# Two mixtures of experts in a six-part decoder: block offsets read one at a time without bounds instructions, and VectorE's steps for the shared experts moved into the next batch's routing chain

## The edit

The four-at-a-time reads (`read_at`) go. Each block's offset is read by a single load that emits no bounds instructions: on TensorE and VectorE at the end of the unit ahead of or at the block's first use, on SyncE just ahead of the block's DMA. In the second mixture VectorE's eight steps for a batch's shared experts become a generator that is advanced one step after every sixth link of the next batch's chain (up to the link PICKS_MADE); the last batch's steps follow its chain. ScalarE computes the next batch's scores ahead of the shared experts' SiLUs instead of behind them.

```diff
@@ -1355,6 +1355,7 @@
             act.activation(SG[:, :], PS[:, GATE_BANK, :], ACT.Silu).then_inc(shared_silu, 1)
 
     def shared_dve(dve, g):
+
         for x in range(2):
             n = 2 * g + x
             for c in range(SHARED):
@@ -1363,9 +1364,11 @@
                 dve.wait_ge(shared_up, m + 1)
                 after(dve, shared_ready, n)
                 dve.tensor_tensor(out=SH[:, c, :], in0=PS[:, UP_BANK, :], in1=SG[:, :], op=ALU.mult).then_inc(shared_h, 1)
+                yield
             dve.wait_ge(shared_ready, n + 1)
             xs = st.X[:, 4 * n:4 * n + 4, :].rearrange("p t d -> p (t d)")
             dve.tensor_tensor(out=xs, in0=PS[:, SUM_BANK, :], in1=xs, op=ALU.add).then_inc(shared_added, 1)
+            yield
 
     def count_pe(pe):
         pe.wait_ge(picked, LINKS * BATCHES)
@@ -1425,13 +1428,13 @@
     def batch_dve(dve, g, bank):
 
         done, first, T = [0], batches[g][0], batches[g][1]
-        PAUSES = (3, 9, 15, PICKS_MADE, PICKS_MADE + 7, PICKS_MADE + 11)
+        PAUSES = (3, 9, 15, PICKS_MADE, PICKS_MADE + 7, PICKS_MADE + 11) if beside else range(6, PICKS_MADE, 6)
 
         def link(ins):
             done[0] += 1
             ins.then_inc(picked, 1)
             dve.wait_ge(picked, LINKS * g + done[0])
-            if beside and done[0] in PAUSES:
+            if done[0] in PAUSES:
                 yield
 
         def pick(left_v, hit_v, chosen_v, n, width, add, tops):
@@ -1689,21 +1692,14 @@
     def exists(b):
         return 0 <= b < NB
 
-    AT_ONCE = 4
-
-    def read_at(at, engine, table, b, last):
-
-        if b % AT_ONCE == 0 and exists(b):
-            values = nc.values_load_multi_w_load_instructions(table[0:1, b:b + AT_ONCE], engines=[engine],
-                                                              min_val=0, max_val=last)[1]
-            at.update(zip(range(b, b + AT_ONCE), values))
-
-    def load_sp(sp, b, at):
+    def load_sp(sp, b):
         i, x = divmod(b, BODY)
         c = x % FLIGHT
         after(sp, block_loaded[c], 16 * (2 * i + x // FLIGHT))
         after(sp, target_ready, b - XS_RING + 1)
         after(sp, y_copied if gated else weighed, b - XS_RING + 1)
+        at = nc.values_load(row_at[0:1, b:b + 1], engines=[mybir.EngineType.SP], min_val=0, max_val=SPARE + (E - 1) * 128,
+                            skip_runtime_bounds_check_because="a region's first row plus 128 times the block's number in it")
         sp.dma_start(XS[:, x % XS_RING, :], rows_dram[bass.ds(at, 128), :]).then_inc(block_loaded[c], 16)
 
     def turn_x_pe(pe, b):
@@ -1711,6 +1707,10 @@
         pe.wait_ge(block_loaded[x % FLIGHT], 16 * (2 * i + x // FLIGHT + 1))
         after(pe, x_copied, b - 1)
         pe.transpose(PS[:, XT_BANK + x % 2, 0:128], XS[:, x % XS_RING, 0:DIM], st.ident[:, :]).then_inc(x_turned, 1)
+
+    def expert_at(engine, table, b, step):
+        return nc.values_load(table[0:1, b:b + 1], engines=[engine], min_val=0, max_val=(E - 1) * step,
+                              skip_runtime_bounds_check_because="a count of E - 1 comparisons, times the step")
 
     def gate_up_pe(pe, b, at):
         x = b % BODY
@@ -1860,15 +1860,13 @@
                 rank_pe(eng, g, RANK_BANK)
                 if g + 1 < BATCHES:
                     batch_pe(eng, g + 1)
-                if gated:
-                    shared_pe(eng, g)
+                shared_pe(eng, g)
         count_pe(eng)
         eng.wait_ge(tables, TABLES)
         eng.wait_ge(w_loaded, 16 * len(w.parts))
 
-        at = {}
+        at = {0: expert_at(mybir.EngineType.PE, weights_at, 0, STRIDE)}
         for u in range(NB + DOWN):
-            read_at(at, mybir.EngineType.PE, weights_at, u, (E - 1) * STRIDE)
             if exists(u):
                 turn_x_pe(eng, u)
             if exists(u - TURN_H):
@@ -1877,19 +1875,21 @@
                 down_pe(eng, u - DOWN, at.pop(u - DOWN))
             if exists(u - GU):
                 gate_up_pe(eng, u - GU, at[u - GU])
+            if u > 0 and exists(u):
+                at[u] = expert_at(mybir.EngineType.PE, weights_at, u, STRIDE)
 
     def act(eng):
         if not beside:
             eng.wait_ge(st.ln_steps, scales_count)
             rows_act(eng, 0)
             turned_act(eng, 0)
+            score_act(eng, 0)
             for g in range(BATCHES):
-                score_act(eng, g)
                 if g + 1 < BATCHES:
                     rows_act(eng, g + 1)
                     turned_act(eng, g + 1)
-                if gated:
-                    shared_act(eng, g)
+                    score_act(eng, g + 1)
+                shared_act(eng, g)
 
         for u in range(NB + DOWN):
             if gated and exists(u - DOWN):
@@ -1912,10 +1912,11 @@
         if not beside:
             start_dve(eng)
             for g in range(BATCHES):
+                steps = shared_dve(eng, g - 1) if g > 0 else iter(())
                 for _ in batch_dve(eng, g, (LOGIT_BANK, RANK_BANK)):
-                    pass
-                if gated:
-                    shared_dve(eng, g)
+                    next(steps, None)
+            for _ in shared_dve(eng, BATCHES - 1):
+                pass
         tables_dve(eng)
         if not gated:
             eng.wait_ge(bias_loaded, 32)
@@ -1932,8 +1933,8 @@
                     gated_dve(eng, u - GU)
                 else:
                     bias_dve(eng, u - GU, at[u - GU])
-            if not gated:
-                read_at(at, mybir.EngineType.DVE, bias_at, u, (E - 1) * 384)
+            if exists(u) and not gated:
+                at[u] = expert_at(mybir.EngineType.DVE, bias_at, u, 384)
         for m in range(GROUPS):
             combine_dve(eng, m)
         if out_dram is None:
@@ -1983,10 +1984,8 @@
             eng.wait_ge(scattered[c], 16 * K * sum(n for _, n in batches[c::ROWS_RING]))
         eng.wait_ge(tables, TABLES)
 
-        at = {}
         for b in range(NB):
-            read_at(at, mybir.EngineType.SP, row_at, b, SPARE + (E - 1) * 128)
-            load_sp(eng, b, at.pop(b))
+            load_sp(eng, b)
         for c in range(FLIGHT):
             eng.wait_ge(block_stored[c], 16 * NB // FLIGHT)
         for m in range(GROUPS):
```

## The program it belongs to

```python
def _L1_ffn_ref(hidden_states, gate_w, gate_bias, gate_proj, up_proj, down_proj, shared_gate_w, shared_up_w, shared_down_w):
    E, K, G, TG, NS, H, I = 16, 4, 4, 2, 2, 128, 176
    ...
    scores = jax.nn.sigmoid(logits)
    sfc = scores + gate_bias[None, :]
    grp = sfc.reshape(T, G, E // G)
    top2, _ = jax.lax.top_k(grp, 2)
    _, gidx = jax.lax.top_k(top2.sum(-1), TG)
    ...
    _, topk_idx = jax.lax.top_k(tmp, K)
    topk_w = topk_w / (topk_w.sum(-1, keepdims=True) + 1e-20)
    ...
    y = jnp.einsum('tei,ehi,te->th', act, down_proj, combine_w)
    y = y + jax.nn.silu(x @ shared_gate_w.T) * (x @ shared_up_w.T) @ shared_down_w.T
```

## The kernel as it stood

| what | value |
|---|---|
| time, median of 3 | 3443.82 us (3439.39 to 3446.66) |
| the profiled execution's own time | 3444.95 us, span 3443.2 us |
| granted TensorE clock, mean | 0.922 |
| busy: PE / DVE / ACT / POOL | 2879.4 / 2349.3 / 1831.0 / 1603.7 us |
| first mixture, block loop: first to last start of a block's turn (136 blocks) | 1511.4 to 1747.6 us |
| second mixture, routing: first to last scatter's start (256 scatters) | 2579.5 to 2941.4 us |
| in it, 2600 to 2920 us | DVE busy 191.50, POOL busy 218.14 in 225 instructions, PE 182.91 |
| second mixture, block loop: first to last start of a block's turn (272 blocks) | 2949.8 to 3375.6 us |
| in it, 2960 to 3375 us | PE busy 380.71, POOL 254.85 in 265, ACT 224.82, DVE 205.46; clock 1.00 |

### Profiler output for the unedited kernel

One profiled execution on the slowest core, in us unless ns is written; L12 is line 12 of the kernel. 1 busy time (PEld: TensorE's weight loads), 2 busy tenths in 40 slices (PEclk: granted clock), 3 DMA queues, 4 the chain that ended last, 5 costly groups with the idle time before them and its releaser, 6 DMA issues.

```text
span 3443.2 us, 86048 instructions
## 1 busy us (share of the span) xinstructions
PE 2879.4 (84%) x27299; PEld 2272.9 (66%) x27299; DVE 2349.3 (68%) x6546; ACT 1831.0 (53%) x5347; POOL 1603.7 (47%) x1907
## 2 busy tenths in 40 slices
PE   4999979999999999947739998999965565699992
PEld 3666669999999999936626666666653333576671
DVE  6787756877777777756675665889875555544446
ACT  3555568778778778724524443455543231355551
POOL 2222143454554554345523332666636766566662
PEclk8999989999999999979968998899977777899996
DMA  7000000000000000032240000000011111333337
GB/s 205 14 12 12 7 10 6 6 16 15 14 14 13 15 14 11 15 104 76 76 127 2 0 0 11 22 22 24 18 56 49 48 47 51 90 86 86 87 85 266
DMA packets 183678, 157.81 MB, mean 46 GB/s; under 512 B 40944, under 2 KB 159168, under 8 KB 183232
## 3 DMA queue, kind: packets, MB, share of 16 engines
q1 hardware_dynamic: 158016, 101.54, 10.8%
q0 software_dynamic: 25344, 52.35, 4.7%
HBM read 89.79 MB, written 64.01 MB: 45 GB/s over the span
## 4 chain that ended last, share of the span: by engine, by line
PE 68%; DVE 16%; issue 7%; DMA 2%; ACT 2%; POOL 2%; DVEq 2%; SPq 1%; ACTq 0%; POOLq 0%
PE PS L636 6%; PE PS L605 6%; PE PS L1719 6%; PE PS L1735 5%; PE PS L614 3%; PE PS L203 3%; PE PS L227 3%; PE PS L213 2%; PE PS L941 2%; PE PS L1727 2%; PE PS L178 2%; PE PS L593 2%; PE PS L971 2%; PE PS L1713 2%; PE PS L955 2%
## 5 line engine op out<-in xcount | busy, mean ns | idle before, releaser
L1812 POOL DMA_INDIRECT moe_results<-moe_Y,moe_target x408 | 393.4, 964 | 303.1 <-ACT moe_Y L1803 120.3
L1515 POOL DMA_INDIRECT moe_slots<-moe_rows,moe_where x384 | 380.1, 990 | 189.5 <-issue 110.2
L689 ACT ACTIVATE cross_E<-PS,cross_neg_top 128x128 f32<-128x128 f32 x1024 | 362.0, 373 | 30.2 <-DVE cross_neg_top L749 29.8
L743 DVE TENSOR_REDUCE cross_top<-PS 128x4 f32<-128x512 f32 x256 | 176.8, 691 | 191.7 <-PE PS L605 190.0
L1719 PE MATMUL PS<-moe_expert_w,moe_xT 128*128 x816 | 290.8, 439 | 0.0
L295 ACT ACTIVATE l_E<-l_E 128x512 f32<-128x512 f32 x256 | 161.5, 631 | 233.7 <-DVE l_E L358 232.0
L1735 PE MATMUL PS<-moe_expert_w,moe_HT 128*128 x1632 | 260.8, 282 | 26.2 <-DVE moe_HT L1775 26.1
L636 PE MATMUL PS<-cross_B,cross_CT 128*128 128x128 f32 x2048 | 271.6, 276 | 12.1 <-DVE X L771 12.1
L636 PEld LDWEIGHTS PS<-cross_B,cross_CT 128*128 128x128 f32 x2048 | 260.4, 191 | 28.6 <-issue 13.6
L605 PE MATMUL PS<-cross_KVT,cross_QA 128*128 128x128 f32 x2048 | 271.6, 276 | 3.9 <-ACT cross_E L689 3.2
L454 POOL TENSOR_TENSOR l_K_own<-l_K,own 128x512 f32<-128x512 f32 x128 | 132.2, 1039 | 265.8 <-ACT l_K L285 184.6
(11 more groups left out here) (335 smaller groups left out, 7951.6 us busy)
## 6 DMA issues: line engine op xcount, KB each, us to landing
moe_XS<-moe_slots SPq DMA_DIRECT2D x408, 65.0 KB, 1.9
moe_expert_w<-moe_results SPq DMA_DIRECT2D x16, 1024.0 KB, 9.7
moe_expert_w<-moe_results SPq DMA_DIRECT2D x16, 512.0 KB, 4.8
moe_results<-moe_Y,moe_target POOLq DMA_INDIRECT x408, 2.2
moe_slots<-moe_rows,moe_where POOLq DMA_INDIRECT x384, 2.3
craw<-in_ctx SPq DMA_DIRECT2D x32, 128.0 KB, 2.7
cross_C<-in_ctx SPq DMA_DIRECT2D x64, 64.0 KB, 2.3
l_cn<-in_ctx SPq DMA_DIRECT2D x16, 256.0 KB, 2.8
```

Of the source, the lines that this page charges most:

```text
L689: act.activation(E[:, u % E_RING, part], PS[:, S_BANK + u % 2, part], ACT.Exp, scale=SCALE, bias=neg_top[:, u % 2, p:p + 1], accum_out=tot ...
L743: dve.tensor_reduce(out=top[:, u % 2, :], in_=by_head(PS[:, S_BANK + u % 2, :]), axis=AX.X, op=ALU.max)\
L1515: pool.indirect_dma_start(out=rows_dram[:, :], out_offset=bass.IndirectOffsetOnAxis(ap=where[:, g % ROWS_RING, j, k:k + 1], axis=0), in_=r ...
L1812: pool.indirect_dma_start(out=y_dram[:, :], out_offset=bass.IndirectOffsetOnAxis(ap=target[:, x % Y_RING:x % Y_RING + 1], axis=0), in_=Y[: ...
```

## Forecast, written ahead of the run

The prediction took the second mixture's routing and both block loops to stand one after another on the path. Minus 38 us (routing), 42 (second loop) and 49 (first loop) sum to minus 129 us, giving 3315 us, range 3280 to 3360.

## Measured

The edit saved 4.0% of the run time.

The changed kernel takes 3308.51 us (median of 4 runs, 3305.17 to 3309.13) against 3445.24 us in the same comparison: a ratio of 0.9604, 95% interval 0.9587 to 0.962. The predicted 3315 us is 6.5 us away and the range holds the time.

The account below looks back on a forecast made before the run.

Parts of the forecast that it names:

- Routing: Second mixture's routing: GpSimd's scatters become the bound, 35.7 us of waits between batches go, some 2 at the end: minus 38 us.
- earlier pad rows: End of the second mixture's routing: pad rows and the first load come earlier, saving some 2 us.
- Second block loop: Second mixture's block loop: a 0.33 us load per block hides nearly whole, 1.41 us instead of 1.565, 272 blocks: minus 42 us.
- The allowance behind it: Second mixture's block loop: of about 1.4 us for TensorE's read every fourth block, 0.8 us was lost, about 0.6 hidden.
- First block loop: First mixture's block loop: GpSimd's 1.27 us store is the floor, VectorE's load partly shows, 1.38 us a block: minus 49 us.
- The strongest rival of the prediction: Both block loops: each load drains TensorE's queue, costing 253 us over 408 blocks, about 3530 us; chance of slower 0.05.

## Looking back

### Why the prediction was right, and where its steps missed

**Main cause.** The kernel is 136.7 us faster (3445.24 to 3308.51 us) because two kinds of idle time on the path went away. The larger one is the bounds instructions (a register operation and an assert for each value) that the engines' sequencers ran behind each offset they read in the mixtures' block loops: with the new routing in both, taking only these away, with the offsets still read four at a time, took 3404.21 to 3294.51 us, 109.7 us. The smaller one is GpSimd's waiting in the second mixture's routing: that half of the change alone took 3441.57 to 3404.21 us, 37.4 us. These two are 147.1 us together, more than the whole change: reading four at a time without bounds was no slower than the single loads of the changed kernel, and its first loop took 181.6 us against 193.5.

**Routing: right in mechanism and size.** The step was that GpSimd's scatters set the pace once VectorE's shared-expert steps stand in the next batch's chain, so that 35.7 us of waits go, with 2 us at the end, 38 us in all. VectorE's placings now come every 36.2 us instead of every 45.6, just above the predicted 33 to 36 and under GpSimd's 40.8. The waits between batches went to zero; the stretch from the first to the last scatter's start fell from 361.9 to 329.3 us, 32.6 us, since seven waits became seven issues of 0.3 us and the scatters' own time grew by about 1 us. Another 3.7 us came after the last scatter's start: its landing took 2.28 us where it took 4.95 before, and SyncE's first read is one load and not a load with four bounds sequences. With the routing half alone the landing took 2.29 us, so that part belongs to the routing. The traces fit the prediction's reason, earlier pad rows: the last pad write, of 1,040 KB, was issued 5.4 us ahead of the last scatter before (2936.0 and 2941.4 us) and 37.7 us ahead in the changed kernel (2824.8 and 2862.5 us). No run moved the pad rows alone, so this cause is not shown.

**Second block loop: right, but sized too small.** The step was that a read of 0.33 us a block hides nearly whole behind the matmuls that TensorE has queued, 1.41 us a block, 42 us. It hides whole: 372.3 us for 272 blocks, 1.37 us each, TensorE busy 349.77 of 350 us, and 53.5 us saved.

**The allowance behind it was too simple.** The prediction took it that about 0.6 us of sequencer time hides at a read. With single reads that keep their bounds instructions, 0.30 + 0.151 + 0.018 us and the gaps between them a block, about 0.55 us by an estimate with two gaps of 0.04 us, the second loop took 412.8 us, and a block about 1.50 us: 0.13 to 0.15 us of a read shorter than 0.6 us showed in every block. What hides once in four blocks does not hide in every block. Between this kernel and the changed one lie 40.5 us in the second loop and 16.6 in the first. With bounds in both, splitting the reads was worth 38.9 us in the two loops (661.8 to 622.9 us); without bounds it was worth nothing, since four at a time took 370.7 us in the second loop and 181.6 in the first, against 372.3 and 193.5 with single loads.

The Trainium skill, "Perfetto Trace Analysis", section "Sequencer Loop", says that the sequencer pushes engine instructions into a queue but executes control instructions itself. By that, a read holds up all that stands behind it, and what was pushed before goes on. The traces agree: TensorE's weight loads waited 96.8 us for "issue" with bounded single reads, between 2900 and 3280 us, and the whole loop grew by only 40.5 us.

**First block loop: right in direction, sized too large.** The step was that GpSimd's store of 1.27 us is the floor and VectorE's read partly shows, 1.38 us a block, 49 us. It was 1.43 us a block, 42.7 us. The bound that was overlooked is the ring of eight load buffers: a buffer's next load waits for ScalarE to weigh the block eight earlier, then for SyncE's read of 0.27 us and a load that took 3.19 us on the chain. TensorE's weight loads waited 33.9 us for these loads in 180 us. With 16 buffers and the same reads this wait fell to 1.7 us and the loop to 170.2 us, 1.26 us a block, about the predicted floor. There GpSimd stores without a longer pause (122 stores of 0.96 us and 0.31 us between them in 155 us) and TensorE is busy all 155 us, so which of the two sets the pace is not shown. Nor is it shown which engine's bounds cost this loop most before, since they were taken away on three engines at once; VectorE's sequencer had 11.5% of the chain there for its reads (1600 to 1660 us).

**The rest.** 3.9 us of the difference lie between the first loop and the routing, in code that the change does not touch. With the routing half alone this stretch was 825.3 us and in the changed kernel 828.0, before 831.9: its executions differ by more than what would have to be explained. The strongest rival of the prediction, that each load drains TensorE's queue, is refuted by the second loop, where TensorE is busy 349.77 of 350 us. That rival's price of 3530 us took 130 us as lost to the reads in the kernel before, and no row gives this figure: against the prediction's own 1.37 and 1.27 us a block the two loops lost 53 and 63 us, 117 us, which would put the rival at about 3543 us.

The errors partly cancel: +11.5 us in the second loop, -6.3 in the first, -1.7 in the routing with its end, and +3.3 elsewhere, 6.8 us in the spans. That the total came this close is in part luck.

### What to carry to other kernels

Count what a sequencer executes itself, loads, register instructions and asserts with the gaps between them, as work on the path of its engine: here 1.4 us at every fourth block cost TensorE 0.8 us, and without the bounds instructions nothing of it was left. What hides once in four blocks need not hide in every block, so take the time per block and not only the lead at one point. When a loop gets faster, look at once for the ring whose round trip binds next: here weigh, read, load and turn over eight buffers, worth another 23 us in the first loop.

### What the runs showed of the hardware that was not expected

Bounds instructions cost more than their recorded time. SyncE's read of four offsets before the change, from the chain that ended last at the start of the second loop:

```profile
2946.45 0.32 SPq L1697
2946.76 0.03 issue
2946.79 0.15 SPq L1697
2946.94 0.05 issue
2946.99 0.02 SPq L1697
2947.01 0.05 issue
2947.06 0.15 SPq L1697
```

Two instructions of 0.15 and 0.02 us take 0.27 us from one value to the next. The Trainium skill, "Perfetto Trace Analysis", section "Sequencer-only Instruction (DRAIN, etc)", says that the profile records only the execution of such an instruction, not its decoding and not the tail behind it. The trace agrees: 0.03 to 0.05 us stand between any two of them.

The load of a block came to bind in a ring that had slack before. In the kernel before, TensorE waited for no block load between 1520 and 1740 us; in the changed kernel its weight loads waited 33.9 us for them between 1520 and 1700 us. The five loads on the chain from 1600 to 1660 us took 2.98 to 3.44 us to land, where the first loop's loads took 1.9 us in the median and 3.2 at most before. A chain runs through the late loads, so that the typical load grew slower is not shown.
